# A graph network's loading stage rearranged, and its degree stage merged into the counting

**Profile.** The page is one execution under the profiler, slowest core; times in us unless marked ns, Lnnn a source line. Parts: engine busy times, 40 slices in busy tenths (PEclk is TensorE's granted clock), DMA queues, the critical chain, the costliest instruction groups (busy, mean ns, idle before and its releaser), DMA issues. The chain is left out here.

```text
span 2285.9 us, 45752 instructions
## 1 busy us (share of the span) xinstructions
PE 1850.5 (81%) x11109; PEld 1388.7 (61%) x11109; DVE 1168.5 (51%) x3575; ACT 769.1 (34%) x1495; POOL 1408.9 (62%) x1448
## 2 busy tenths in 40 slices
PE   3666679999958888888787878887877889888896
PEld 2444434444447677767675667766665767767775
DVE  6999976444243444444443444444444344444443
ACT  6888844444341222222221222222222121111221
POOL 0333334443037777777766777777776777777776
PEclk8888889999966888788977898899888787787777
DMA  4000034443044554455444454454543544444443
GB/s 89 0 0 0 0 83 115 113 115 77 1 123 120 133 134 128 132 133 141 128 110 124 129 133 129 127 137 133 137 131 105 131 125 122 122 121 129 128 123 104
DMA packets 244899, 243.77 MB, mean 107 GB/s; under 512 B 80027, under 2 KB 211386, under 8 KB 244834
## 3 DMA queue, kind: packets, MB, share of 16 engines
q1 hardware_dynamic: 204514, 160.32, 26.1%
q0 software_dynamic: 40320, 82.66, 14.5%
HBM read 203.78 MB, written 39.03 MB: 106 GB/s over the span
## 5 line engine op out<-in xcount | busy, mean ns | idle before, releaser
L1786 POOL DMA_INDIRECT shared<-src_table,idx x1224 | 1162.7, 950 | 397.6 <-issue 349.7
L1870 ACT ACTIVATE shared<-bank,b_col 128x512 f32<-128x512 f32 x312 | 214.3, 687 | 850.1 <-PE bank L1984 848.7
L1984 PE MATMUL bank<-ident,shared 128*128 128x128 f32 x1248 | 280.2, 317 | 200.5 <-DMA shared<-src_table,idx 197.9
L1993 PE MATMUL bank<-w,shared 128*128 128x128 f32 x2496 | 420.5, 323 | 2.6 <-ACT shared L1870 2.6
L2003 PEld LDWEIGHTS bank<-shared 128*128 128x128 f32 x2496 | 391.9, 238 | 33.9 <-DVE shared L1602 15.6
L2003 PE MATMUL bank<-shared 128*128 128x39 f32 x2496 | 387.1, 315 | 23.9 <-DVE shared L1623 22.8
L1984 PEld LDWEIGHTS bank<-ident,shared 128*128 128x128 f32 x1248 | 188.5, 159 | 344.5 <-DMA shared<-src_table,idx 266.9
L1993 PEld LDWEIGHTS bank<-w,shared 128*128 128x128 f32 x2496 | 381.7, 233 | 3.4 <-issue 3.4
L1623 DVE TENSOR_TENSOR shared<-bank,b_neg 128x512 f32<-128x512 f32 x312 | 215.2, 690 | 223.6 <-PE bank L1993 221.7
L1561 DVE COPY idx<-src_sb 128x4 int32 (+1 forms) x312 | 61.0, 196 | 372.0 <-PE bank L1984 359.0
L1973 PE MATMUL bank<-shared,w1c_pair 96*128 96x512 bf16 x624 | 220.9, 440 | 14.4 <-DMA shared<-edge_table 14.4
(11 more groups left out here) (239 smaller groups left out, 2099.4 us busy)
## 6 DMA issues: line engine op xcount, KB each, us to landing
shared<-edge_table SPq DMA_DIRECT2D x316, 192.0 KB
shared<-dst_short SPq DMA_DIRECT2D x316, 117.0 KB
shared<-src_table,idx POOLq DMA_INDIRECT x1224
edge_table<-x_nm SPq DMA_DIRECT2D x104, 128.0 KB, 2.4
shared<-dst_table SPq DMA_DIRECT2D x312, 29.2 KB
x_nm<-in_edge_q SPq DMA_DIRECT2D x13, 512.0 KB, 3.7
edge_table<-x_nm SPq DMA_DIRECT2D x104, 64.0 KB, 1.9
dst_table<-shared SPq DMA_DIRECT2D x47, 96.0 KB
```

What stands on the lines that cost most here:

```text
L1786: pool.indirect_dma_start(out=rows[:, j, :], out_offset=None, in_=frm, in_offset=bass.IndirectOffsetOnAxis(ap=by[:, j:j + 1].bitcast(U32), ...
L1870: act.activation(r1[:, k % 2, :], z[k % 2][:, :], ACT.Relu, bias=b1_col[:, 0:1]).then_inc(relu1_done, 1)
L1984: ins = pe.matmul(z[k % 2][:, t * P:(t + 1) * P], rows[:, k * TPC + t, :], ident[:, :], start=False, stop=(t == TPC - 1), is_transpose=True)
L1993: ins = pe.matmul(y[k % 2][:, t * P:(t + 1) * P], r1[:, k % 2, t * P:(t + 1) * P], w2[:, :], start=True, stop=True)
```

**Starting point.**

| what | us |
|---|---|
| median of 3 runs | 2288.15 |
| lowest, highest | 2284.66, 2290.28 |
| the profiled execution's own time | 2287.69 |
| its span in the profile | 2285.9 |
| loading stage, last busy instruction ends | 42.61 |
| counting stage, first to last busy instruction | 44.90 to 292.32 |
| degree stage, first to last busy instruction | 293.85 to 297.96 |
| first busy instruction of the GCN layers | 299.67 |
| mean granted TensorE clock, share of full speed | 0.843 |

**Task.**

```python
h = jnp.maximum(_layernorm(x, axis=-1), 0.0)
x = x + _L0_gnn_ref(h, edge_index, W1, b1, W2, b2, W3, b3)
h = jnp.maximum(_layernorm(x, axis=-1), 0.0)
x = x + _L1_gnn_ref(h, edge_attr_32, ...)

def gcn_layer(x, W, b, src, dst, num_nodes):
    h = x @ W
    deg = jnp.zeros((num_nodes,), dtype=h.dtype).at[dst].add(1.0) + 1.0
    dinv = jax.lax.rsqrt(deg)
    coef = dinv[src] * dinv[dst]
    msg = h[src] * coef[:, None]
    agg = jnp.zeros_like(h).at[dst].add(msg)
    agg = agg + h * (dinv * dinv)[:, None]
    return agg + b
```

**Change tried.** In loading, the first GCN weight is issued first of the weights and has a semaphore of its own, on which TensorE's first product waits; the split of the message weights and the negated bias move from groups 4 and 5 to behind the measuring of the last group (NG is 7); the identity on the diagonal of the counts is written by VectorE after all its groups, where ScalarE wrote it after its first group. The degree stage is no longer a stage: its work stands at the end of the counting stage, behind waits on the last additions, and its TensorE outputs go to bank 5 instead of bank 0. The counting stage's loop is moved below the definition of convert, which it now calls.

```diff
--- before.py
+++ after.py
@@ -318,6 +318,7 @@
         first_sem = loaded.num
         loaded_idx = sem("loaded_idx")
         loaded_x = sem("loaded_x")
+        loaded_first = sem("loaded_first")
         pool_done = sem("pool_done")
         dve_done = sem("dve_done")
         act_done = sem("act_done")
@@ -398,7 +399,7 @@
         early_stored = sem("early_stored")
         early_ready = sem("early_ready")
         gathered = [sem(f"gathered{j}") for j in range(SLOTS * TPC)]
-        all_sems = [loaded, loaded_idx, loaded_x, pool_done,
...
+        all_sems = [loaded, loaded_idx, loaded_x, loaded_first, pool_done,
...
@@ -581,7 +582,7 @@
             return columns.rearrange("p (b f) -> p b f", f=P)
 
 
-        WEIGHT_LOADS = 2 * LAYERS + 23
+        WEIGHT_LOADS = 2 * LAYERS + 22
         CLEARED_BY_DVE = 4096
         rows_in = node_stages(0, x_nm)
         rows_in["last"] = rows_in["turn"] + 2
@@ -602,7 +603,8 @@
                 def row(v, n):
                     return v.rearrange("(o f) -> o f", o=1).to_broadcast([n, P])
 
-                small = [(wg[:, l, :], w_gcn[l]) for l in range(LAYERS)]
+                sp.dma_start(wg[:, 0, :], w_gcn[0]).then_inc(loaded_first, 16)
+                small = [(wg[:, l, :], w_gcn[l]) for l in range(1, LAYERS)]
                 small += [(bg[:, l:l + 1], col(b_gcn[l])) for l in range(LAYERS)]
                 small += [(w1ab[:, 0:P], msg_w[0][0:P, :]), (w1ab[:, P:2 * P], msg_w[0][P:2 * P, :]),
                           *((w1c[r * ED:(r + 1) * ED, :], msg_w[0][2 * P:2 * P + ED, :]) for r in range(3)), (w2[:, :], msg_w[1]), (w3[:, :], msg_w[2]),
@@ -642,11 +644,6 @@
                 def weighted_out(n, b, nb):
                     act.wait_ge(products_ready, n + 1)
                     act.activation(weighted[:, cols(b, nb)], bank[4 + n % 2][:, 0:nb * P], ACT.Copy).then_inc(weighted_ready, 1)
-                    if n == 0:
-
-                        act.wait_ge(counts_cleared, 2)
-                        act.activation(on_diagonal, ident[:, :].unsqueeze(1).to_broadcast([P, BLOCKS - 1, P]), ACT.Copy)
-                        act.activation(counts[:, BLOCKS - 1, cols(BLOCKS - 1, 1)], ident[:, :], ACT.Copy)
 
                 nodes_on_act(rows_in, act, (rows_in["turn"] + 2, weighted_out))
 
@@ -720,9 +717,8 @@
 
                 def measure_x(n, b, nb):
                     measure(rows_in, dve, n, b, nb)
-                    if n == 4:
+                    if n == NG - 1:
                         split_features_weights()
-                    if n == 5:
                         negate_bias()
 
                 def split_features_weights():
@@ -743,7 +739,14 @@
                     link(dve.tensor_scalar(b2_neg[:, :], b2_neg[:, :], -1.0, None, ALU.mult))
                     link(dve.tensor_tensor(be_c3_row[:, :], be_row[:, :], c3_row[:, :], ALU.add))
 
+                def set_diagonal():
+
+                    dve.wait_ge(counts_cleared, 2)
+                    dve.tensor_copy(on_diagonal, ident[:, :].unsqueeze(1).to_broadcast([P, BLOCKS - 1, P]))
+                    dve.tensor_copy(counts[:, BLOCKS - 1, cols(BLOCKS - 1, 1)], ident[:, :])
+
                 nodes_on_dve(rows_in, dve, (0, measure_x))
+                set_diagonal()
 
             @block.tensor
             def _(pe):
@@ -754,7 +757,7 @@
 
                 def first_products(n, b, nb):
                     if n == 0:
-                        pe.wait_ge(loaded, 16 * WEIGHT_LOADS)
+                        pe.wait_ge(loaded_first, 16)
                     pe.wait_ge(columns_ready, n + 1)
                     if n >= 2:
                         pe.wait_ge(weighted_ready, n - 1)
@@ -932,6 +935,14 @@
                         prepare(ITERS - 1, k + 1)
                     add_degrees(ITERS - 1, k)
 
+                b, nb = GROUPS[0]
+                link = Chain(dve, measured)
+                dve.wait_ge(degrees_added, CHUNKS + 2)
+                link(dve.tensor_reduce(deg_max[:, :], deg[:, 0:N], AX.X, ALU.max))
+                dve.tensor_scalar(sparse_i[:, :], deg_max[:, :], float(DENSE_MAX), None, ALU.is_gt)
+                dve.wait_ge(columns_rooted, 1)
+                dve.reciprocal(dinv_nm[:, b:b + nb], dinv_nm[:, b:b + nb])
+
             @block.tensor
             def _(pe):
 
@@ -964,6 +975,11 @@
                                                  key_onehot[:, k % 2, t, h * HALF:(h + 1) * HALF],
                                                  start=(t == 0), stop=(t == TPC - 1))
                         last.then_inc(counted, 1)
+                b, nb = GROUPS[0]
+                pe.wait_ge(degrees_added, CHUNKS + 2)
+                for t in range(nb):
+                    last = pe.matmul(bank[5][:, t:t + 1], deg[0:1, cols(b + t, 1)], ones[0:1, 0:1], start=True, stop=True)
+                last.then_inc(columns_done, 1)
 
             @block.scalar
             def _(act):
@@ -1003,6 +1019,11 @@
                     if k + 1 < SLOTS:
                         sources((ITERS - 1) * SLOTS + k + 1, k + 1)
                     copy_sums((ITERS - 1) * SLOTS + k, k)
+                b, nb = GROUPS[0]
+                act.wait_ge(columns_done, 1)
+                act.activation(dinv_nm[:, b:b + nb], bank[5][:, 0:nb], ACT.Sqrt, bias=1.0).then_inc(columns_rooted, 1)
+                act.wait_ge(window_added, CHUNKS + 2)
+                convert(act, 0, True)
 
             @block.gpsimd
             def _(pool):
@@ -1016,11 +1037,6 @@
                         pool.wait_ge(window_added, c + 2)
                         w = count_words[:, :, bass.ds(at, CWIN // 4)]
                         pool.tensor_tensor(w, w, sum_words[:, k % 2, :, :], ALU.add).then_inc(window_added, 1)
-
-        with nc.Fori(0, passes):
-            with phase("count") as block:
-                count_engines(block)
-
 
         SPLIT_DMAS = QUARTERS * 16
         STORES = 4
@@ -1080,29 +1096,9 @@
                 ins.then_inc(block_ready[g % 2], 1)
 
 
-        with phase("degree") as block:
-            @block.tensor
-            def _(pe):
-                b, nb = GROUPS[0]
-                for t in range(nb):
-                    last = pe.matmul(bank[0][:, t:t + 1], deg[0:1, cols(b + t, 1)], ones[0:1, 0:1], start=True, stop=True)
-                last.then_inc(columns_done, 1)
-
-            @block.scalar
-            def _(act):
-                b, nb = GROUPS[0]
-                act.wait_ge(columns_done, 1)
-                act.activation(dinv_nm[:, b:b + nb], bank[0][:, 0:nb], ACT.Sqrt, bias=1.0).then_inc(columns_rooted, 1)
-                convert(act, 0, True)
-
-            @block.vector
-            def _(dve):
-                b, nb = GROUPS[0]
-                link = Chain(dve, dve_done)
-                link(dve.tensor_reduce(deg_max[:, :], deg[:, 0:N], AX.X, ALU.max))
-                dve.tensor_scalar(sparse_i[:, :], deg_max[:, :], float(DENSE_MAX), None, ALU.is_gt)
-                dve.wait_ge(columns_rooted, 1)
-                dve.reciprocal(dinv_nm[:, b:b + nb], dinv_nm[:, b:b + nb])
+        with nc.Fori(0, passes):
+            with phase("count") as block:
+                count_engines(block)
 
         sparse = nc.values_load(sparse_i[0:1, 0:1], min_val=0, max_val=1)
 
```

More of the change, by code:

```diff
@@ L400, in gnn_program @@
         gathered = [sem(f"gathered{j}") for j in range(SLOTS * TPC)]
-        all_sems = [loaded, loaded_idx, loaded_x, pool_done, dve_done, act_done, pe_done, pe2_done, stored,
+        all_sems = [loaded, loaded_idx, loaded_x, loaded_first, pool_done, dve_done, act_done, pe_done, pe2_done, stored,
                     idx_ready, onehot_ready, onehot_t_ready, seg_done, window_added, gathers_begun, z_done, relu1_done, y_done,
```

**Outcome.** Change in run time: -0.40%.

The changed kernel takes 2280.77 us (median of 10 runs, 2277.89 to 2287.78), the kernel before, run beside it, 2290.24 us (10 runs, 2284.66 to 2294.25). The ratio is 0.9960, with a 95% interval of 0.9947 to 0.9972: 9.2 us less, between 6.4 and 12.1. (It compares all the runs; the two medians alone stand 9.5 us apart.) The profiled execution took 2283.67 us, with a span of 2282.1 us and a mean granted clock of 0.85.

A forecast was written before the change was run, and what follows sets the result against it. Two short stages ending at barriers were taken to bound the gain: 3.4 us from loading plus 2.4 from the merged stage, 5.8, trimmed to 5.5 for oversights: 2288.15 - 5.5 = 2282.6 us, range 2278 to 2288.

The forecast's parts named there:

- Direction and mechanism: Loading and degree stages: both short and ended by a barrier, so time counts only if a stage's last instruction moves; 5.8 us summed.
- The merged stage: Between counting and layers: maximum goes under the last counting, conversion still follows POOL's last addition, one barrier goes; 2.4 us gained.
- The root inside the loop: Sqrt in the counting loop brings a 1.28 us table load; with the clock falling differently, about 2295 us; slower given 0.06.
- Loading: Pipeline over seven row groups: without the waits for late weights the stage ends near 39.2 instead of 42.61, 3.4 us gained.
- The walk through the rounds: Loading's rounds with unchanged durations: fourth group normalised near 25.0, next shift held until about 31.8, VectorE's last columns about 36.3.
- the 1.8 to 3.3: End of loading: time in us for VectorE to write the diagonal, judged by its other copies and memsets.
- The likeliest case: Whole kernel: 2282.6 us, a change within 0.3%, close to its edge at 2281.3; chance 0.56.
- the case given 0.38: Whole kernel: faster by more than 0.3%, below the edge at 2281.3 us; chance 0.38.

**Why the prediction was right or wrong.**

**The outcome and its main cause.** The change made the kernel 9.2 us faster (6.4 to 12.1; ratio 0.9960). Shown by the timelines, 8.31 us are gained by the time the GCN layers start: 5.12 us in loading, because no engine waits for the late weight loads in the middle of the rounds any more, 2.55 us because the degree stage is no longer a stage of its own, and 0.64 us in the counting loop. "Loading" is the stage that normalises the rows of x group by group, turns each group into columns on TensorE and multiplies it by the first weight. In it TensorE's first product waited for all weights, and VectorE waited for them and for head_rows before it split the message weights in the middle of the rounds. With both waits gone and the diagonal of the counts left on ScalarE, counting started at 39.76 us instead of 44.90. With the loading part alone it started at 39.89, and with the merged stage alone the stretch from POOL's last addition to the layers took 4.80 us instead of 7.35: the two parts keep their sizes apart and together. The ratio's interval holds 8.3 us. The timed runs of the two parts by themselves (3.4 us less, between 0.5 and 6.6, and 1.6 us less, between 4.6 less and 1.6 more) are too coarse to show the sum.

**Direction and mechanism: right.** The prediction said that both parts act at the ends of stages closed by a barrier, where a saving reaches the total. What is saved does reach the start of the layers in each of the seven changed kernels.

**The merged stage: right.** Forecast 2.4 us, measured 2.55. The maximum of 3.41 us went under the last counting and the conversion, the conversion still followed POOL's last addition, and the end of the stage, forecast at 1.7 to 2.1 us for barrier, loop and loaded value, took 1.89. The root inside the loop brought no table load.

**Loading: right in mechanism, mis-sized.** This is the step that was off: "The stage ends near 39.2: 3.4 us gained". It ended at 37.46, and 5.12 us were gained at counting's start. The walk through the rounds hit the first part well (normalising of the fourth group forecast near 25.0, came at 24.90; VectorE's next shift after the split forecast about 31.8, came at 31.60). It then put VectorE's last copy of columns at 36.3, and it came at 35.37: 0.9 us, of which 0.2 were there at the shift already. The other 0.7 must lie in the turn of the sixth group and the products behind it, for its normalising took 1.65 us before and after. With the durations of the trace before, a turn is 1.1 us in most rows (1.11 us at 36.04, where the granted clock was 0.52, near the 1.2 GHz level, over 36 to 38.6); after the change the turns at 26.59, 29.58 and 33.50 took 0.66 us each, with the clock granted at 1.00, the 2.4 GHz level. That is 0.44 us of the 0.7; how the walk placed the rest isn't on record. The granted clock alone doesn't tell the two apart: the turn at 24.55, also at 1.00, took 1.12. From that copy's start to the stage's end was taken as 2.9 us and was 2.09: 0.8 us. There the whole diagonal took 1.88 us (35.58 to 37.46), at the low end of the 1.8 to 3.3 that the forecast had bounded by copies and memsets of other kinds.

The Trainium skill, "VectorE: DVE Perf Modes", section "Mode 2×_2P — use both read ports for one tensor", says that a single-source copy between places in SBUF can handle two elements a cycle even in f32. This trace agrees: the diagonal's copy of 3072 f32 elements took 1.75 us, 0.57 ns for each, about half of what each of the 3125 f32 elements cost in the maximum (3.41 us, 1.09 ns for each).

The clock was not what made the gain, though it moves tenths of it. With the loading part alone the clock was granted at 0.80 over 30 to 37.6 us, and the last ten matmuls took 2.34 us instead of 1.34. Counting still started at 39.89, 0.11 us later than in the changed kernel. The comparison isn't a clean one: in that trace the third group's turn took 0.66 us instead of 1.12, so the sixth group was normalised 0.46 us earlier (31.34 against 31.80), and the slower end used that up. From the sixth group's normalising to the start of counting the same instructions took 7.98 us in the changed kernel, 8.55 with the loading part alone and 9.18 where TensorE was made to wait for all weights. Of the 5.12 us gained, 4.75 are there when the sixth group is normalised (31.80 against 36.55).

**What the prediction did not see: that the loading changes are worth what they are only together.** It priced them in one walk. With TensorE made to wait for all weights again, counting started 4.45 us later, 3.25 of it by the time the sixth group was normalised and 1.20 in slower turns and products behind that. With only the split put back in the middle, 2.41 us later. With only the diagonal put back on ScalarE, 0.02 us earlier: ScalarE's last copy then ended the stage at 37.45, by chance where VectorE's diagonal had ended it (37.46). And with only TensorE's wait taken out of the kernel before (the first weight on a semaphore of its own), 0.61 us were gained: about half because the weights landed earlier in that trace, and the rest is one turn that took 0.71 us instead of 1.02. These do not add: each of the two waits hid the other. VectorE's and ScalarE's queues run in program order, so a wait inside one round holds every later one. The Trainium skill, "PSUM — Partial Sum Buffer", section "Engine vs sequencer instructions", states that the queues of ScalarE and VectorE are strictly first in, first out; the trace before agrees, where the shift of the fourth group ran at 29.08 us, behind the split, though its root had been done at 24.94:

```profile
24.64 0.30 ACT L513 ACTIVATE rstd<-mv,eps_col 128x4 f32<-128x4 f32 x1
...
29.08 0.16 DVE L454 SCALAR_TENSOR_TENSOR shift<-mv,rstd 128x4 f32<-128x4 f32 x1
```

**The counting loop: missed, and its cause stays open.** The sum had nothing for it; 0.64 us came. Its stretch was 246.4 to 246.8 us in the four kernels that have the merged stage together with two or all three of the loading changes, and 247.25 to 247.6 us in the four others, those with one part alone among them. Neither part alone makes it, and the start time doesn't either (246.71 us in a kernel that starts at 44.23). The lead is not a fixed amount for each of the 104 chunks either: against the kernel before, the changed kernel was 0.60 us ahead at the 21st chunk, 1.03 at the 33rd, 0.45 at the 85th and 0.65 at the last. The granted clock doesn't sort the eight: over 45 to 287 us it was 0.87 both in a kernel whose stretch is 246.52 us and in one whose stretch is 247.32. Each stretch is from one trace, and no run shows what makes the difference.

**The range and the chances.** 2282.6 us with a range of 2278 to 2288 holds the 2280.77. The likeliest case, a change within 0.3%, was not what came: the ratio of 0.9960 lies past that edge, in the case given 0.38, though by little: the interval reaches up to 0.9972, where the edge is 0.9970. Two things carried it over: the 1.7 us by which loading was sized too small, and the 0.6 us of the counting loop. The difference between 8.3 and 9.2 us is within the interval. A single pair of profiles would mislead here: what follows the start of the layers, the same work in all eight kernels, took from 1980.7 to 1990.7 us.

**What to carry to other kernels.**

When engines run a pipeline of rounds in program order, look for every wait on a late load inside it, not only the longest: taking TensorE's away alone gave at most 0.6 us here, taking both 5.1. Work moved off an engine pays only where that engine isn't waiting anyway: the same 3 us of diagonal were worth 2.1 us with one order of the rounds and nothing with another. And where a change acts ahead of a long stage whose time scatters by 10 us, read the gain at the next barrier and use the timed rounds only to see that it is not lost.

**What the runs showed of the hardware.**

- The same copy of the identity into 128x3072 uint8 took 1.75 us on VectorE and 2.75 us on ScalarE.
- A stage of its own with three short dependent steps costs more than its barrier. Merging it took away 1.53 us from POOL's end to its first instruction and 1.25 us for which the conversion stood behind products and root. It left 0.04 us between POOL and the conversion, and put 0.18 us on the end of the merged stage.
- The same four f32 matmuls of 128x128 that turn a group took 0.66 us at some places and 1.12 us at others, and both were seen with the clock granted at 1.00.
